# Local transformer stages: order of the products between the turns of a tile, other PSUM banks, layers written out, and norm rows shared with ScalarE

### What is the reference?

```python
def ffn_of_L1(x, ...):                       # DEPTH 6, HEADS 16, WINDOW 32;  in L3: 2 layers, 8 heads, window 64
    for i in range(DEPTH):
        x = attn_layer(shift_tokens(x), Wqkv[i], q_scale[i], k_scale[i], Wo[i]) + x
        x = ffn_layer(shift_tokens(x), ln_g[i], ln_b[i], W1[i], b1[i], W2[i], b2[i]) + x
    return x

def attn_layer(x, Wqkv, qs, ksc, Wo):
    q, k, v = split(x @ Wqkv)                # heads of 64
    q, k = l2norm(q) * qs, l2norm(k) * ksc   # then the rotary tables, scaled per position
    out = local_attention(q, k, v)           # each query sees its own and WINDOW earlier keys, masked softmax
    return out @ Wo

def ffn_layer(x, g, bln, W1, b1, W2, b2):
    xn = (x - mean(x)) / sqrt(var(x) + 1e-05) * g + bln
    a, gate = split(xn @ W1 + b1)
    return a * gelu(gate) @ W2 + b2

x = x + sublayer(layernorm(x))               # eight times; the layer norm is the class Norm
```

### Which lines change?

In a steady step, TensorE's order goes from turn o, turn k, project k, turn probs, output product, turn q, project q, attend, project v, scores to turn o, project k, turn k, output product, turn probs, the first q product, turn q, the other q products, attend, project v, scores. The turned output of `l1f` goes to banks `OUT`, `OUT + 1`, and the waits that guarded the shared banks go. ScalarE copies the next x tile right after v, squares and copies the first k product ahead of the exp, and copies both turned k behind it. At a layer's end, TensorE runs the last variance ahead of the first up product, ScalarE does three of four `normal` before the last `deviation` and the fourth after the second gelu, and VectorE waits for the rotary tables at unit 3 * NB instead of ahead of the first gate. The hardware loops over layers (`Fori`) on four engines become Python loops; the loops over tile pairs stay. In `Norm`, ScalarE makes the last 8 of 16 rows of tiles from an offset that VectorE adds.

```diff
@@ class Norm
-        for t in range(TILES):
+        dve.scalar_tensor_tensor(out=self.offset[:, :], in0=self.moments[:, :, 0], scalar=-1.0, in1=self.rstd[:, :],
+                                 op0=ALU.mult, op1=ALU.mult).then_inc(self.offset_ready, 1)
+        for t in range(TILES // 2):
             dve.tensor_scalar(H[:, t, :], X[:, t, :], self.moments[:, t, 0:1], self.rstd[:, t:t + 1],
                               ALU.subtract, ALU.mult).then_inc(self.h_ready, 1)
+    def late(self, act, first, end):
+        if first == TILES // 2:
+            act.wait_ge(self.offset_ready, 1)
+        for t in range(first, end):
+            act.activation(self.core.H[:, t, :], self.core.X[:, t, :], ACT.Identity, bias=self.offset[:, t:t + 1],
+                           scale=self.rstd[:, t:t + 1]).then_inc(self.h_late_ready, 1)
...
@@ local_transformer
-        TURN_O = [TURN, TURN + 1] if TG == 2 else [OUT + 1]
+        TURN_O = [OUT + 2 - TG + j for j in range(TG)]
@@ on all four engines
-                with pe.Fori(0, LAYERS - 1) as l:
+                for l in range(LAYERS - 1):
@@ tensor: turn_k, turn_probs, turn_o
-                    if steps_of(t)[3]:
-                        pe.wait_ge(oT_ready, (n - 1) * TG)
...
-                    else:
-                        pe.wait_ge(oT_ready, n * TG)
...
-                    if steps_of(t)[2]:
-                        pe.wait_ge(qT_ready, (n + 2) * TG)
@@ tensor: step
                     if last:
                         turn_o(n0, t)
+                    if front:
+                        project_k(n0, t, b)
                     if front and early(t):
-                        project_k(n0, t, b)
                         project_q(n0, t, b)
...
                         turn_k(n0, t)
...
-                    if front and not early(t):
-                        project_k(n0, t, b)
-                    if back:
-                        turn_probs(n0, t, middle)
-                    between()
+                    if last and not back:
+                        between()
                     if last:
...
                         mm.then_inc(y_ready, 1)
+                    if back:
+                        turn_probs(n0, t, middle)
+                        between()
+                    if front and not early(t):
+                        project_q(n0, t, b, KC, KC + 1)
                     if middle:
                         turn_q(n0, t)
                     if front and not early(t):
-                        project_q(n0, t, b)
+                        project_q(n0, t, b, KC + 1, QKC)
@@ tensor: layer
                     mean(l, 3)
+                    variance(l, 3)
                     pe.wait_ge(loaded_f, (l + 1) * DMA)
                     up(l, 0)
-                    variance(l, 3)
@@ scalar: step
                             act.copy(v[b][:, chunk(c)], bank[:, V_BANK[c], :]).then_inc(v_ready, 1)
+                    if front and not early(t):
+                        act.copy(x_tile[b][:, :], ...).then_inc(x_tile_ready, 1)
...
-                    if front and not early(t):
-                        act.copy(x_tile[b][:, :], ...).then_inc(x_tile_ready, 1)
...
-                    if middle:
-                        keep_k(n0, t, b, 0)
+                    if front and not early(t):
+                        raw_out(n0, t, 0, 1)
                     if back:
                         act.wait_ge(centred_ready, 1 + (n0 + t) + 1)
                         act.activation(probs[:, :, :], probs[:, :, :], ACT.Exp).then_inc(exp_ready, 1)
-                    if middle and TG == 2:
-                        keep_k(n0, t, b, 1)
+                    if middle:
+                        for j in range(TG):
+                            keep_k(n0, t, b, j)
...
-                        raw_out(n0, t, 0, 1)
+                        raw_out(n0, t, 1, KC)
                     between()
                     if back:
                         keep_probs(n0, t, 0)
                         keep_probs(n0, t, 1)
                     if front and not early(t):
-                        raw_out(n0, t, 1, KC)
+                        raw_out(n0, t, KC, KC + 1)
...
-                        raw_out(n0, t, KC, QKC)
+                        raw_out(n0, t, KC + 1, QKC)
@@ scalar: layer
-                    normal(l, 0)
+                    for c in range(CHUNKS - 1):
+                        normal(l, c)
                     deviation(l, 3)
-                    for c in range(1, CHUNKS):
-                        normal(l, c)
                     for u in range(UNITS):
                         gelu(l, u)
+                        if u == 1:
+                            normal(l, CHUNKS - 1)
@@ vector: layer
-                    if more:
-                        dve.wait_ge(tables_ready, (l + 2) * 4)
                     for u in range(UNITS):
...
                         if more and u == 3 * NB:
                             norms_k(n1, -2)
+                            dve.wait_ge(tables_ready, (l + 2) * 4)
```

More of the change, by code:

```diff
@@ L109, in __init__ @@
         self.rstd_ready, self.h_ready = s.sem("norm_rstd_ready"), s.sem("norm_h_ready")
+        self.offset, self.offset_ready, self.h_late_ready = s.sb("norm_offset", [P, TILES]), s.sem("norm_offset_ready"), s.sem("norm_h_late_ready")
         self.turned_ready, self.HT_ready = s.sem("norm_turned_ready"), s.sem("norm_HT_ready")
@@ L133, in turn @@
         for t in range(TILES):
-            pe.wait_ge(self.h_ready, t + 1)
+            if t < TILES // 2:
+                pe.wait_ge(self.h_ready, t + 1)
+            else:
+                pe.wait_ge(self.h_late_ready, t - TILES // 2 + 1)
             c, k = t // PER_BANK, t % PER_BANK
@@ L138, in turn @@
                 turn.then_inc(self.turned_ready, 1)
+    def late(self, act, first, end):
[4 more added lines that the diff above has]
+                           scale=self.rstd[:, t:t + 1]).then_inc(self.h_late_ready, 1)
     def keep(self, act, banks):
+        self.late(act, TILES // 2, TILES - PER_BANK)
         for c in range(CHUNKS):
+            if c == 1:
+                self.late(act, TILES - PER_BANK, TILES)
             act.wait_ge(self.turned_ready, c + 1)
@@ L364, in _ @@
             def _(pool):
-                pool.wait_ge(norm.h_ready, TILES)
+                pool.wait_ge(norm.h_ready, TILES // 2)
+                pool.wait_ge(norm.h_late_ready, TILES // 2)
                 pool.tensor_tensor(X[:, :, :], X[:, :, :], H[:, :, :], ALU.add).then_inc(skipped, 1)
@@ L1043, in step @@
                         pool.wait_ge(raw_ready, 1 + (n + 1) * KC)
-                        if early(t):
+                        if not (isinstance(t, int) and t == -2):
                             pool.wait_ge(k_turned, n * TG)
@@ L1065, in _ @@
                 step(-2, 0, 0)
-                with pool.Fori(0, LAYERS - 1) as l:
+                for l in range(LAYERS - 1):
                     layer(l)
@@ L1322, in _ @@
                 turn_z(0, PROJ)
-                pe.wait_ge(norm.h_ready, TILES)
+                pe.wait_ge(norm.h_ready, TILES // 2)
+                pe.wait_ge(norm.h_late_ready, TILES // 2)
                 pe.wait_ge(loaded_a, DMA)
@@ L1402, in step @@
                             act.copy(v[b][:, chunk(c)], bank[:, V_BANK[c], :]).then_inc(v_ready, 1)
+                    if front and not early(t):
+                        act.copy(x_tile[b][:, :], xT[:, bass.ds((t + 2) * P, P)] if not isinstance(t, int)
+                                 else xT[:, (t + 2) * P:(t + 3) * P]).then_inc(x_tile_ready, 1)
                     if middle:
@@ L1412, in step @@
                                      bank[:, TURN_O[j], :].rearrange("p (j m) -> p j m", m=P)).then_inc(oT_ready, 1)
-                    if front and not early(t):
-                        act.copy(x_tile[b][:, :], xT[:, bass.ds((t + 2) * P, P)] if not isinstance(t, int)
-                                 else xT[:, (t + 2) * P:(t + 3) * P]).then_inc(x_tile_ready, 1)
                     if front and early(t):
@@ L1496, in _ @@
                 norm.root(act)
+                norm.late(act, TILES // 2, TILES)
                 act.wait_ge(constants, 3 * DMA)
@@ L1500, in _ @@
                 raw_out(0, -2, 0, QKC)
-                with act.Fori(0, LAYERS - 1) as l:
+                for l in range(LAYERS - 1):
                     layer(l, True)
@@ L1532, in turned_q @@
                     n = n0 + (t + 2)
-                    if early(t) and k == KC:
+                    if not (isinstance(t, int) and t == -2) and k == KC:
                         dve.wait_ge(q_turned, n * TG)
@@ L1639, in _ @@
                 norms_q(0, -2)
-                with dve.Fori(0, LAYERS - 1) as l:
+                for l in range(LAYERS - 1):
                     layer(l, True)
```

### What did one profiled run look like?

One profiled execution on the slowest core, in us unless ns is written; L12 is line 12 of the kernel. 1 busy time (PEld: TensorE's weight loads), 2 busy tenths in 40 slices (PEclk: granted clock), 3 DMA queues, 4 the chain that ended last, 5 costly groups with the idle time before them and its releaser, 6 DMA issues. The chain is left out here.

```text
span 5365.5 us, 142156 instructions
## 1 busy us (share of the span) xinstructions
PE 4725.9 (88%) x55982; PEld 2943.0 (55%) x55982; DVE 3419.5 (64%) x7381; ACT 3170.5 (59%) x6344; POOL 1475.2 (27%) x1066
## 2 busy tenths in 40 slices
PE   6999999789898988989889769978999999997787
PEld 3349999656565565656656523334444444444554
DVE  4349999777475665747657478854555565655564
ACT  3348888566565665656656457754555655565554
POOL 0010000076464655737556211100000000004442
PEclk8999999899999999999999879999999999998999
DMA  0000000022121221212212110000000000002221
GB/s 24 18 19 0 0 0 0 38 56 68 50 67 52 66 66 54 63 54 64 65 56 66 53 37 20 14 13 9 3 3 1 3 3 3 3 1 66 68 59 49
DMA packets 100495, 181.67 MB, mean 34 GB/s; under 512 B 22401, under 2 KB 30032, under 8 KB 98757
## 3 DMA queue, kind: packets, MB, share of 16 engines
q1 hardware_dynamic: 100164, 176.95, 11.9%
HBM read 46.45 MB, written 4.19 MB: 9 GB/s over the span
## 5 line engine op out<-in xcount | busy, mean ns | idle before, releaser
L689 PE MATMUL rec_bank<-rec_state,rec_a 128*128 128x128 f32 x5280 | 620.4, 277 | 17.9 <-issue 9.6
L1108 PE MATMUL l1f_bank<-l1f_pack_a,l1f_x_tile 128*128 128x512 f32 x1152 | 588.0, 622 | 41.3 <-DVE l1f_part L983 16.5
L689 PEld LDWEIGHTS rec_bank<-rec_state,rec_a 128*128 128x128 f32 x5280 | 600.3, 192 | 35.4 <-ACT rec_state L738 18.4
L738 ACT ACTIVATE rec_state<-rec_inner 128x256 f32<-128x256 f32 x1320 | 527.9, 418 | 112.2 <-DVE rec_inner L780 87.5
L1906 ACT COPY ghost_probsT<-ghost_bank 128x512 f32<-128x512 f32 (+1 forms) x584 | 320.3, 555 | 445.4 <-PE ghost_bank L1854 443.2
L780 DVE TENSOR_TENSOR rec_inner<-rec_bank,rec_drive 128x256 f32<-128x256 f32 x1320 | 533.6, 422 | 44.3 <-PE rec_bank L689 25.7
L1940 DVE TENSOR_SCALAR_CACHE_REDUCE ghost_probs<-ghost_bank 128x512 f32<-128x512 f32 (+3 forms) x624 | 359.9, 616 | 249.8 <-PE ghost_bank L1845 249.8
L993 POOL TENSOR_TENSOR l1f_turned_qk<-l1f_turned_qk,l1f_rnorm 128x1024 f32<-128x1024 f32 x192 | 370.5, 1931 | 255.4 <-DVE l1f_turned_qk L988 230.7
L1854 PEld LDWEIGHTS ghost_bank<-ident,ghost_probs 128*128 128x128 f32 x2160 | 232.0, 142 | 322.9 <-issue 249.5
L1854 PE MATMUL ghost_bank<-ident,ghost_probs 128*128 128x128 f32 x2160 | 359.1, 289 | 43.9 <-DVE ghost_probs L1957 43.9
L2389 ACT ACTIVATE null_probsT<-null_bank 128x512 f32<-128x512 f32 (+3 forms) x640 | 307.3, 533 | 138.7 <-PE null_bank L2264 128.9
(11 more groups left out here) (469 smaller groups left out, 9305.0 us busy)
## 6 DMA issues: line engine op xcount, KB each, us to landing
l1f_v_window<-l1f_v SPq DMA_DIRECT2D x576, 128.0 KB, 2.3
l1f_v_window<-l1f_v SPq DMA_DIRECT2D x384, 64.0 KB, 2.0
l1f_pack_a<-in_l1f_pack_a SPq DMA_DIRECT2D x6, 2176.0 KB, 8.1
l3f_v_window<-l3f_v SPq DMA_DIRECT2D x64, 192.0 KB, 2.9
l3f_v_window<-l3f_v SPq DMA_DIRECT2D x64, 128.0 KB, 2.4
moe_pack<-in_l_pack SPq DMA_DIRECT2D x17, 257.0 KB, 2.7
l3f_v_window<-l3f_v SPq DMA_DIRECT2D x64, 64.0 KB, 2.0
l1f_pack_f<-in_l1f_pack_f SPq DMA_DIRECT2D x6, 601.0 KB, 4.8
```

The lines of the kernel that those rows point to most:

```text
L689: mm = pe.matmul(bank[g][:, k * CUTS:(k + 1) * CUTS], a[:, j, :], left, start=(k == 0), stop=(k == GB - 1), skip_group_check=True)
L738: act.activation(group(state, g)[:, :, l, 1:], inner[g][:, :, :], ACT.Tanh).then_inc(state_ready[g], 1)
L1108: return pe.matmul(bank[:, to, :], x_tile[b][:, :], w_qkv[:, at + c * BANK:at + (c + 1) * BANK], start=True, stop=True)
```

### How fast was the old version?

| | before |
|---|---|
| time, median of 3 | 5359.45 us (5354.61 to 5368.46) |
| profiled execution: its time, its span | 5367.23 us, 5365.5 us |
| TensorE matmul busy | 4725.9 us, 88% |
| VectorE busy | 3419.5 us, 64% |
| ScalarE busy | 3170.5 us, 59% |
| GpSimd busy | 1475.2 us, 27% |
| mean granted TensorE clock | 0.963 |
| instructions | 142156 |

### Did it help?

Faster: a run takes 5.2% less time than it did.

| | before | after |
|---|---|---|
| time, median of 4 runs | 5360.64 us | 5087.03 us |
| ratio to before, 95% interval | | 0.9482, 0.9470 to 0.9494 |
| profiled span | 5365.5 us | 5086.6 us |
| TensorE matmul busy | 4725.9 us, 88% | 4604.8 us, 91% |
| mean granted TensorE clock | 0.963 | 0.971 |

Three stretches of the profiled executions carry it: l1f 207.3 us, l3f 41.8 us, and 28.5 us ahead of l1f, where the change touches only the norm.

The account below looks back on a forecast made before the run. TensorE was taken to bound the local transformers' tile steps; steady steps (76 and 20 us), layer ends (50) and norm (7) sum to 153 us, shaded to 145: 5215 us, 8 in 10 between 5145 and 5285.

Parts of the forecast that it names:

- Three waits of TensorE can be won, up to 1.5 us a step: l1f's 84 steady steps: 0.73 us for the shared bank, 0.47 in the v products, 0.34 for the normalised o.
- I take part of it back: Steady steps: turn q would wait some 0.5 us for probs copies; 0.9 us a step, 76 us; l3f 0.7 each, 20.
- The bank as the first wait to go: l1f, after turn o: TensorE idles 0.73 us until ScalarE empties the shared bank, 76 times, 57.5 us in all.
- The layer's end, 50 us: First gate 4.96 us after first gelu; about 4.3 go in six layers, gelu about 3 us earlier in eight.
- The norm's shared rows, 7 us: Norm in seven stages: sharing its rows saves perhaps 1 us each, 7 us.
- Layers written out save little: Loops over layers written out: little saving, no size given.
- Slower, if ScalarE becomes the pace: 112 steady steps: ScalarE's chain, exp behind raw, makes each 1 us longer, 5415 us; slower by over 0.3%: 0.04.

### Why was the prediction right in direction and too small?

The forecast was 5215 us (5145 to 5285), faster with 0.93; measured were 5087.03 us, a gain of 273.6 us where 145 were given. The main cause of the measured time is that TensorE, which paces the tile steps of the local transformers, now runs through a step of l1f without a listed wait for another engine: a steady step there fell from 15.76 to 14.34 us, 1.41 us or 119 us in 84 steps. A steady step of l3f fell from 10.73 to 9.82, 0.91 us or 26 us in 28, and still holds a wait of 1.14 us. Point by point:

- **Three waits of TensorE can be won, up to 1.5 us a step.** Right in the sum, not in the parts. The wait for the copies of the turned output was worth 0.89 us, more than the 0.73 listed: the row behind turn o started 1.82 us after it and now starts 0.93 us after it. The v products gave 0.36 of their 0.47 us. The wait of 0.34 us for the normalised o stood in every second step only (10.4 us, 30 times, in all of l1f); two steps in a row differed by 0.41 us before and by 0.24 after, so it gave some 0.09 us a step. What is left, under 0.1 us, comes from rows in between that follow one another sooner, less what turn q waits.
- **"I take part of it back": turn q would wait some 0.5 us for the probs copies, so 0.9 us a step.** This is the step that failed: the wait was sized at 0.5 us and measured 0.12, and 1.41 us a step came where 0.9 was counted, 43 us in l1f and 6 in l3f. Of the 0.5 us a step too little, 0.4 is this wait; 0.1 more was taken off without a reason (1.5 less 0.5 made 0.9). Turn q starts 0.98 us after the q product ahead of it, and the other q product is followed after 0.86: 0.12 us of waiting. ScalarE's row of work from the copies of the turned output to the probs copies had been added up by durations. These are 6.74 us in the step after, and 0.22 us of idling comes on top, but from first start to last end it is 6.32 us: a piece starts about 0.11 us before the one ahead has ended (squares at 1789.65 lasting 0.60, raw at 1790.14). The trace of before showed it too: a k copy of 0.58 us at 1906.20 was followed by the exp at 1906.68. The Trainium skill, page "ScalarE: Activation LUTs", section "What ACT_TABLE_LOAD costs", says that back-to-back activations overlap by about 93 ns; the trace has 110 ns in most places. With all q products put behind turn q, turn q waited 0.82 us for the probs copies, 74.0 us over 90 times: this is the wait that the q product put ahead of turn q fills.
- **The bank as the first wait to go.** Right as a mechanism, but not enough alone. With only the banks of the turned output moved, a step of l1f took 15.25 us and the kernel 5304.48: turn k then waited for GpSimd's scaled k in every second step (15.1 us, 40 times). The new order fills that stretch with the k products. With turn k ahead of the k products and turn probs ahead of the output product again, the kernel was 85 us slower than the full change, with all q products behind turn q 134 us, and either part of the order on top of the banks made a step no better than 15.20 us. The gain needs both at once, as a wait moves to the next unfilled place.
- **The layer's end, 50 us.** Right in mechanism, but 50 us were counted and undone alone it cost 67. The first gate came 8.0 us earlier in a layer with a successor (7.3 were said), but TensorE's clock was left out. Before, it was granted at 0.60 in the 8 us behind the wait, after at 1.00. With the layer's end alone put back it was 0.77 there, and the stretch between the layers grew by 9.9 us, not 8.0; 1.7 of these two more are a down and an up product that ran slower behind the gate.
- **The norm's shared rows, 7 us.** Wrong twice. The sharing itself saved nothing that can be seen (from l1f's start to the end 4060.0 us with it and 4053.2 without). But it rounds otherwise: (x - mean) * rstd became x * rstd + offset in half of the rows, and the recurrence, which repeats its pass until nothing moves, needed 19 passes, not 20. Undoing the norm alone brought the pass back and took 27 us. That part of the gain is luck: nothing in the change aimed at it, and another rounding could as well have added a pass. The Trainium skill, page "ScalarE: Activation LUTs", section "Step-by-step: what each stage is for", says that ScalarE applies scale and bias as one fused multiply-add with a single rounding. In this kernel VectorE subtracts the mean and multiplies instead. Whether this rounding or that of the offset decides the pass was not tried apart.
- **Layers written out save little.** Right: with the four loops over layers put back, l1f and l3f together took 4.3 us more (and the whole kernel 12, most of it in stages that the edit doesn't touch).
- **Slower, if ScalarE becomes the pace.** It didn't in l1f: in the step after, ScalarE stands 0.51 us for turn o and 0.22 us for a k product, and TensorE 0.12 us for ScalarE. In l3f it came in part: ScalarE copies the turned k behind raw and exp, and TensorE stands 1.14 us a step for it ahead of turn probs (35.8 us, 30 times), where it stood 0.56 us for the exp in a steady step before. The other waits that went were worth more. With turn k, turn probs and ScalarE's copies in the old order, a steady step of l3f took 9.63 us, not 9.82, though the stage as a whole took 462.2 us, not 458.3.

By their own measures, the steady steps (145 us), the layer's end (67), the pass (27) and the loops (4) make 243 of some 278 us. The rest stood in no term of the forecast and wasn't taken apart. Part of it lies in the stretch between two layers of l1f, which fell from 93.5 to 79.0 us while the layer's end accounts for 9.9 of these 14.5, and part in the last three steps of a layer (46.1 us in the mean of six layers before, 41.9 after).

### What carries over to other kernels?

When one engine paces a step and its rows are nearly gapless, sum the distances between the starts of its rows where none waits, and take that as the floor: here 14.0 us, and the step came to 14.22. Do the same for the engine that feeds it, since its durations added up overstate its row. Then put other work of that engine into each wait, and judge all places at once, because a part of the order alone only moved the wait. An order that leaves the steady steps of one stage without a wait (l1f) can open a new wait in a smaller stage made by the same code (l3f), so look at the waits of both. And when a loop ends on its data, count its turns before and after: a change of rounding far upstream can be worth more, or cost more, than the work it was meant to save.

### What did the runs show of the hardware?

- ScalarE's pieces overlap by 0.11 us in most places: an exp of 1.07 us was followed after 0.96 us, squares of 0.60 us after 0.49.
- TensorE's granted clock was 0.60 in the 8 us that followed 18 us with 8.9 us of work, and 1.00 in those that followed 10.6 us with 8.4 us of work. Four pieces of an up product took 3.62 us in the first case (before, at 1380.60) and 1.88 in the second.
- A turn of the hardware loop over tile pairs shows as 0.24 us in every second step (14.22 and 14.46), 0.17 of it listed as `issue` ahead of turn o. The 0.41 us between the steps of before (15.55 and 15.96) hold the wait for the normalised o as well.
